# Layer normalisation's scale and shift moved from VectorE to ScalarE, with another order around Sinkhorn

**Trace summary.** One profiled execution on the slowest core, in us unless ns is written; L12 is line 12 of the kernel. 1 busy time (PEld: TensorE's weight loads), 2 busy tenths in 40 slices (PEclk: granted clock), 3 DMA queues, 4 the chain that ended last, 5 costly groups with the idle time before them and its releaser, 6 DMA issues.

```text
span 862.3 us, 14026 instructions
## 1 busy us (share of the span) xinstructions
PE 734.9 (85%) x2938; PEld 491.3 (57%) x2938; DVE 702.2 (81%) x3157; ACT 250.6 (29%) x476; POOL 426.7 (49%) x546
## 2 busy tenths in 40 slices
PE   5888988028999999869999999699999779899993
PEld 3763456026756757546567575475685437556751
DVE  7899999999997999889989998899989996821013
ACT  2251345013313415323134163230341023213300
POOL 3123364267049706691398056922890459457005
PEclk9998999557999999989999999899999959999998
DMA  8211042000030100030121000200010002001001
GB/s 249 93 36 64 0 145 76 0 0 1 2 110 26 62 1 2 1 98 0 39 96 61 1 0 0 99 1 13 26 62 2 1 1 98 1 12 38 1 0 49
DMA packets 20200, 33.80 MB, mean 39 GB/s; under 512 B 3976, under 2 KB 5128, under 8 KB 20128
## 3 DMA queue, kind: packets, MB, share of 16 engines
q1 hardware_dynamic: 20128, 33.06, 11.5%
HBM read 24.66 MB, written 8.39 MB: 38 GB/s over the span
## 4 chain that ended last, share of the span: by engine, by line
DVE 37%; PE 36%; issue 21%; DVEq 3%; ACT 1%; POOL 1%; DMA 0%; POOLq 0%; ACTq 0%
PE sb L531 17%; DVE x L1121 10%; PE ub L531 9%; PE rb L531 8%; DVE uv L1150 5%; DVE red L1149 3%; DVE uv L1145 3%; DVE red L1143 2%; DVE kt L1141 2%; DVE kt L1147 2%; DVEq L1157 2%; DVE bst L1227 1%; DVE z L1225 1%; PE tb L531 1%; DVE lz L1095 0%
## 5 line engine op out<-in xcount | busy, mean ns | idle before, releaser
L531 PE MATMUL sb<-dn,rT 128*128 128x512 f32 x512 | 233.9, 604 | 0.0
L1121 DVE SCALAR_TENSOR_TENSOR x<-h,coef,x 128x128 f32<-128x128 f32 x384 | 164.8, 474 | 5.4 <-issue 4.7
L360 POOL TENSOR_TENSOR held<-none 128x1 f32<-128x1 f32 x84 | 18.8, 224 | 297.0 <-DVE mv L1230 229.8
L531 PEld LDWEIGHTS sb<-dn,rT 128*128 128x128 f32 x512 | 96.7, 192 | 101.1 <-issue 98.6
L531 PE MATMUL ub<-x1T_hi,w_hi 128*128 128x512 f32 x256 | 74.2, 413 | 19.3 <-ACT rT L892 13.4
L1149 DVE TENSOR_REDUCE red<-kt 128x16 f32<-128x64 f32 (+1 forms) x356 | 82.4, 267 | 2.5 <-DVE red L1149 0.9
L531 PE MATMUL ub<-plus,x1T_lo 128*128 128x128 f32 x128 | 30.2, 364 | 58.2 <-ACT x1T_lo L765 29.3
L912 ACT ACTIVATE rts<-rb,rw 128x512 f32<-128x512 f32 x32 | 22.0, 687 | 186.7 <-PE rb L531 186.7
L1225 DVE TENSOR_TENSOR z<-sb,rts 128x512 f32<-128x512 f32 x32 | 21.5, 672 | 65.2 <-issue 45.4
L1150 DVE RECIPROCAL uv<-red 128x16 f32<-128x16 f32 (+1 forms) x356 | 71.7, 239 | 1.6
L1145 DVE RECIPROCAL uv<-red 128x16 f32<-128x16 f32 (+1 forms) x356 | 71.7, 239 | 0.0
(11 more groups left out here) (197 smaller groups left out, 1383.6 us busy)
## 6 DMA issues: line engine op xcount, KB each, us to landing
xin<-in_x_dram SPq DMA_DIRECT2D x32, 256.0 KB, 5.0
x<-in_x_dram SPq DMA_DIRECT2D x32, 256.0 KB, 2.7
out_dram<-x SPq DMA_DIRECT2D x32, 256.0 KB, 2.0
dn<-in_L_ffn_up_w_dram SPq DMA_DIRECT2D x1, 2048.0 KB, 10.1
dn<-in_L_ffn_down_w_dram SPq DMA_DIRECT2D x1, 2048.0 KB, 10.4
h<-in_L_cond_weight_dram SPq DMA_DIRECT2D x1, 1024.0 KB, 8.7
z<-in_L_ffn_fc_w_dram SPq DMA_DIRECT2D x2, 512.0 KB, 7.7
rT<-in_L_cond_weights_dram SPq DMA_DIRECT2D x4, 64.0 KB, 4.7
```

Source lines behind the costliest of these rows:

```text
L531: return nc.tensor.matmul(o, lhsT=l, rhs=r, start=start, stop=stop)
L1121: v.scalar_tensor_tensor(xs, src, c, xs, ALU.mult, ALU.add).then_inc(mix, 1)
```

**Starting point.**

- time, median of 3: 862.03 us
- profiled execution: 863.98 us, span 862.3 us
- busy: TensorE, VectorE, GpSimd, ScalarE: 734.9, 702.2, 426.7, 250.6 us
- mean granted TensorE clock: 0.934
- VectorE's quarter starts (first operation of `first`): 372.18 and 546.8 us
- mixing of a tile alone, GpSimd busy: 6.98 + 1.92 us
- mixing of a tile alone, GpSimd idle: 3.24 + 0.87 us

**Computes.**

```python
h = einsum('bct,bcd->bdt', x, W[condition])            # layer 0: a small matrix per batch entry
logits = rms_norm(h) @ W_res/W_pre/W_post.T + bases    # 24 per row
H_res = sinkhorn_log(res_logits, num_iters=50, tau=0.1)   # 4 x 4 per row
H_pre, H_post = softmax(pre_logits), softmax(post_logits)
y = einsum('btnc,btn->btc', streams(h), H_pre) @ W_branch
x = x + einsum('btij,btjc->btic', (1 - g) * I + g * H_res, streams(h)) + y * H_post
# layer 1
r = relu(x @ w_up) ** 2
s = r @ w_down + (sum of the two largest gate logits) * (x @ w_experts)
x = x + (s - mean(s)) * rsqrt(var(s) + 1e-5) * gamma + beta
```

**Modification.** ScalarE applies mean and inverse deviation to tiles 0 to 6 of a quarter, as one activation with a scale and a bias per row; tile 7 stays on VectorE. GpSimd computes the bias as well, so an inverse deviation takes four operations instead of two. ScalarE's first Sinkhorn exponentials move from the end of a quarter into the next quarter's up projection, and those of the absorption from chunk 1 to chunk 4. VectorE mixes tiles 4 and 5 alone, between the pieces of `first`, and interleaves units 0 and 1 with tiles 6 and 7; units 2 and 3 run alone. GpSimd splits the branch input in two and finishes tiles 4 and 5 ahead of the inverse deviations of tiles 6 and 7.

```diff
...
         rw = sb("rw", [P, NG, GT])
         bst = sb("bst", [P, 2, 6])
         mv = sb("mv", [P, 4, 2])
-        lnr = sb("lnr", [P, 2, 2])
+        lnr = sb("lnr", [P, 4, 4])
 
         x1rows = [x1T[1], x1T[0]]
 
...
         PARTS = ((0, 0), (1, 0), (0, 1))
         GATES_AT = 2
         BRANCH_AT = 4
-        ABSORB_AT = 1
+        ABSORB_AT = 4
         Z = 4
         POST, SMX, XP, COEF, AB = 11, 2, 6, 3, 3
 
...
             inverse_rms(0, L0T, 1)
             diagonals(1)
 
-            def branch_input(q, par):
-
-                pool.wait_ge(smx_ok, q + 1)
-                hold()
-                for n in range(NS):
+            def branch_input(q, par, streams=range(NS)):
+
+                if 0 in streams:
+                    pool.wait_ge(smx_ok, q + 1)
+                    hold()
+                for n in streams:
                     if n > 1:
                         pool.wait_ge(xp_st, XP * q + 2 * n - 1)
                         hold()
...
                         i.then_inc(xp_st if n < NS - 1 else xpre_ok, 1)
 
             def inverse_deviation(n, t):
-                if t > GT:
-                    pool.wait_ge(nrm_ok, n - 1)
+
+                s = t % 4
                 pool.wait_ge(ln_ok, n + 1)
                 hold()
-                pool.tensor_scalar(lnr[:, t % 2, 0:1], mv[:, t % 4, 1:2], LN_EPS, 1.0, ALU.add, ALU.mult).then_inc(dev_step, 1)
-                pool.wait_ge(dev_step, n + 1)
-                pool.tensor_tensor(lnr[:, t % 2, 1:2], lnr[:, t % 2, 0:1], mhalf[:, 0:1], ALU.pow).then_inc(dev_ok, 1)
+                pool.tensor_scalar(lnr[:, s, 0:1], mv[:, s, 1:2], LN_EPS, 1.0, ALU.add, ALU.mult).then_inc(dev_step, 1)
+                pool.tensor_scalar(lnr[:, s, 2:3], mv[:, s, 0:1], -1.0, 1.0, ALU.mult, ALU.mult).then_inc(dev_step, 1)
+                pool.wait_ge(dev_step, 3 * n + 2)
+                pool.tensor_tensor(lnr[:, s, 1:2], lnr[:, s, 0:1], mhalf[:, 0:1], ALU.pow).then_inc(dev_step, 1)
+                pool.wait_ge(dev_step, 3 * n + 3)
+                pool.tensor_tensor(lnr[:, s, 3:4], lnr[:, s, 2:3], lnr[:, s, 1:2], ALU.mult).then_inc(dev_ok, 1)
 
             def add_beta(t):
                 pool.tensor_tensor(x1[:, t, :], x1[:, t, :], betab[:, :], ALU.add).then_inc(beta_ok, 1)
...
                     last_stream(q, t, par)
                 inverse_deviation(n, 0)
                 add_beta(0)
-                finish(n, 0)
+                if more:
+                    branch_input(q + 1, 1 - par, range(0, 2))
                 inverse_deviation(n + 1, 1)
                 low_rows(q, 1)
+                finish(n, 0)
                 add_beta(1)
+                inverse_deviation(n + 2, 2)
                 finish(n + 1, 1)
                 if more:
-                    branch_input(q + 1, 1 - par)
-                for t in range(2, GT):
-                    inverse_deviation(n + t, t)
-                    add_beta(t)
-                    finish(n + t, t)
+                    branch_input(q + 1, 1 - par, range(2, NS))
+                add_beta(2)
+                inverse_deviation(n + 3, 3)
+                finish(n + 2, 2)
+                add_beta(3)
+                finish(n + 3, 3)
                 if prepares:
                     diagonals(q + 2)
                 for t in range(GT, QT):
...
                     low_rows(q + 1, 0)
                 elif more:
                     low_row(q + 1, GT - 1)
+                finish(n + 4, 4)
+                finish(n + 5, 5)
                 if prepares:
                     inverse_rms(q + 2, RING + LOOPT * (q + 1), 0)
                     inverse_rms(q + 2, RING + LOOPT * (q + 1), 1)
                 inverse_deviation(n + 6, 6)
-                finish(n + 4, 4)
                 inverse_deviation(n + 7, 7)
-                for t in range(GT + 1, QT):
-                    finish(n + t, t)
+                finish(n + 6, 6)
+                finish(n + 7, 7)
 
             with pool.Fori(0, NQ - 2) as q:
                 quarter(q, q % 2, True, True)
...
             def sink_first(q):
                 sink(q, 1, soft[:, :, :, :], soft[:, :, :, :], ACT.Exp)
                 sink(q, 2, kt[:, :, :, :], lzr[:, :, :, :], ACT.Exp)
+
+            def sink_kernel(q):
                 sink(q, 3, kep, lz[:, :, :, :], ACT.Exp)
 
             def sink_absorb(q):
...
                 sink(q, 5, kep, lz[:, :, :, :], ACT.Exp)
 
             sink_first(0)
+            sink_kernel(0)
             for l in range(LC):
                 out_of(N_G1 + l, gT[:, 0, l, :], PB[(N_G1 + l) % 4][:, :])
             for n, use in enumerate(SPLIT):
...
             branch_T(2 * L0T, 0)
             branch(2 * L0T, NG)
 
+            def normalise(q, t):
+
+                act.wait_ge(dev_ok, QT * q + t + 1)
+                nc.scalar.activation(z[:, t % 4, :], z[:, t % 4, :], ACT.Identity, bias=lnr[:, t % 4, 3:4],
+                                     scale=lnr[:, t % 4, 1:2]).then_inc(nrm_ok, 1)
+
             def quarter(q, ring, par, more, prepares):
                 for g in range(NG):
                     for c in range(IC):
...
                         if c == GATES_AT:
                             act.wait_ge(gate_ps, NG * q + g + 1)
                             copy(gts, RB[0:2 * NE, :]).then_inc(gT_ok, 1)
+                        if more and (g, c) == (0, 2):
+                            sink_first(q + 1)
+                        if more and (g, c) == (0, 4):
+                            sink_kernel(q + 1)
+                        if (g, c) == (1, 2):
+                            normalise(q, 2)
+                        if (g, c) == (1, 3):
+                            normalise(q, 3)
                         if more and (g, c) == (1, ABSORB_AT):
                             sink_absorb(q + 1)
                         if more and (g, c) == (1, BRANCH_AT):
...
                         act.wait_ge(sh_rd, n + 1)
                         nc.scalar.activation(rts[:, t % 2, :], RB[:, :], ACT.Copy,
                                              scale=rw[:, g, j:j + 1]).then_inc(rt_ok, 1)
+                        if j == GT - 1:
+                            normalise(q, g * GT)
                     if g == 0:
                         high_rows(q, 1)
-                        for j in range(GT):
+                        parts(q, 1, 0)
+                        normalise(q, 1)
+                        for j in range(1, GT):
                             parts(q, 1, j)
                 if prepares:
                     high_rows(q + 1, 0)
+                    normalise(q, GT + 1)
                     for j in range(GT):
                         parts(q + 1, 0, j)
-                    sink_first(q + 2)
                 elif more:
                     high_rows_and_parts(q + 1, 0)
+                    normalise(q, GT + 1)
+                else:
+                    normalise(q, GT + 1)
+                normalise(q, GT + 2)
 
             high_rows_and_parts(0, 0)
-            sink_first(1)
             with act.Fori(0, NQ - 2) as q:
                 quarter(q, RING + LOOPT * q, q % 2, True, True)
             quarter(NQ - 2, RING + LOOPT * (NQ - 2), (NQ - 2) % 2, True, False)
...
+            def first_scaled(q):
...
+            def first_columns(q):
...
+            def first_kernel(q):
...
                 v.tensor_scalar(coef[:, :, 0:16:NS + 1], coef[:, :, 0:16:NS + 1], gsig[:, 3:4], None, ALU.add).then_inc(coef_st, 1)
                 dve.wait_ge(coef_st, n + 3)
 
-            first(0)
+            first_scaled(0)
+            first_columns(0)
+            first_kernel(0)
             softmaxes(0)
             iterations(0, 0, 1)
             units(0, 0, ABSORB)
...
 
             def normalise(q, t):
                 dve.wait_ge(dev_ok, QT * q + t + 1)
+                dve.wait_ge(nrm_ok, QT * q + t)
                 hold()
-                v.tensor_scalar(z[:, t % 4, :], z[:, t % 4, :], mv[:, t % 4, 0:1], lnr[:, t % 2, 1:2],
+                v.tensor_scalar(z[:, t % 4, :], z[:, t % 4, :], mv[:, t % 4, 0:1], lnr[:, t % 4, 1:2],
                                 ALU.subtract, ALU.mult).then_inc(nrm_ok, 1)
 
             def quarter(q, par, more):
...
                         mixing(q + 1, t, 1 - par, RING + YT + LOOPT * q)
 
                 if more:
-                    first(q + 1)
+                    first_scaled(q + 1)
+                mixing(q, GT, par)
+                if more:
+                    first_columns(q + 1)
+                mixing(q, GT + 1, par)
+                if more:
+                    first_kernel(q + 1)
+                routing(q, 0)
+                if more:
                     iterations(q + 1, 0, 1)
-                early(0, GT)
-                early(1, GT + 1)
-                routing(q, 0)
-                early(2, GT + 2)
-                early(3, GT + 3)
+                early(0, GT + 2)
+                early(1, GT + 3)
                 norm(q, 0)
                 if more:
                     softmaxes(q + 1)
```

(53 more changed lines are left out.)

**Effect.** Change in run time: +1.9%.

The kernel after takes 878.27 us (median of 4 runs, 877.48 to 880.61) against 861.58 us before (861.11 to 865.2), ratio 1.0189 with a 95% interval of 1.0155 to 1.0223: 16.7 us more, where 867 us (846 to 877) was forecast. The profiled execution of after took 877.48 us with a span of 875.8 us, 13.5 us over the span before; the two profiled executions stand closer than the medians, since before's was one of its slower runs and after's its fastest.

The account below looks back on a forecast made before the run. The prediction took VectorE to close the loop, with TensorE also near its limit. To 862 us it added 6.4 us for boundary delays and subtracted 1.7 us for the tail: 867 us, range 846 to 877.

Parts of the forecast that it names:

- VectorE closes the loop: Across quarters: VectorE, carrying the next quarter's Sinkhorn iterations and mixing, sets the pace; TensorE started earlier should only wait longer.
- TensorE's two stalls: At two quarter boundaries: the change removes 6.81 us stalls and slow matmuls, 17 us in all, but little of it counts.
- the other side, 845 us: Rival: VectorE's loop has slack and TensorE's stall was on the path, so both stalls come through: 845 us; faster 0.36.
- VectorE's stage: VectorE ahead of the mixing: normalisations leave, uninterleaved Sinkhorn units and tiles mixed alone cost more; zero, give or take 2 us.
- The boundary costs 2.7 us at two boundaries: Two quarter boundaries: two GpSimd finishes and longer deviations ahead of tile 7's deviation delay VectorE about 2.7 us each.
- The boundary of the third quarter costs 1 us: Third boundary: the same GpSimd work ahead of tile 7's deviation delays VectorE by 1 us.
- The tail gains 1.7 us: At the kernel's end: fewer finishes are left, so the tail gains about 1.7 us.

**Why the prediction had the direction right and the size wrong.**

The main cause of the 16.7 us is the new order around Sinkhorn, not the move of the normalising to ScalarE. With Sinkhorn's order put back on VectorE and ScalarE and everything else of the change kept, the kernel takes 862.6 us, as before (861.6). With the order put back in the first of the four quarters only, it takes 867.4 us: 10.9 of the 16.7 us come through that quarter.

What happens in it: TensorE's up projection goes in chunks of 128 columns, which ScalarE empties one by one. The change hangs ScalarE's first Sinkhorn exponentials on chunks 2 and 4 of the first group of tiles. It hangs the absorption (VectorE folds Sinkhorn's factors into the matrix, by way of a logarithm and an exponential of ScalarE) on chunk 4 of the second group, where it stood at chunk 1. In the next quarters TensorE starts 5 us ahead of VectorE, so those chunks are nearly done when VectorE asks: its one long wait for a Sinkhorn result is 3.1 us there (3.4 before). In the first quarter TensorE starts its up projection 3.8 us behind VectorE (200.27 against 196.45 us), and VectorE waits 5.4, 2.2 and 5.2 us for ScalarE's Sinkhorn results and 2.4 us for a tile: 15.2 us, where the kernel before waited 6.6. The absorption begins 93.0 us after the quarter's start instead of 81.6, the coefficients come 9.8 us later, and the quarter takes 189.6 us instead of 176.2. That the order costs this in the first quarter is shown by the runs; that it is TensorE's late start there which makes it cost more than later is read from the trace, and no run gave that quarter a lead.

The new place of the absorption and the new head (`first` cut in pieces with two tiles mixed between them, its exponentials later) need each other: with only the head put back in that quarter the kernel takes 875.4 us (the absorption still waits for chunk 4, 8.06 us), and with only the absorption moved back to chunk 1, in all quarters, 892.2 us (ScalarE stands 8.27 us). The Trainium skill, page "PSUM — Partial Sum Buffer", section "Engine vs sequencer instructions", says that the queues of ScalarE, VectorE and GpSimd are strictly first in, first out. The trace agrees: ScalarE's logarithm goes out at 289.16 us, right behind the square of chunk 4, and in the run with the absorption at chunk 1 the copies behind the waiting logarithm kept TensorE idle for 5.16 us.

Step by step:

- **VectorE closes the loop, so TensorE's two stalls of 6.81 us, some 17 us with their slow matmuls, bring little.** True from the second quarter on. The stalls (6.81 and 6.64 us) are gone and TensorE starts its next quarter 5 us ahead of VectorE, but it waits 11.03 us for the mixed tiles at each of the first two boundaries in place of 1.8. This is also why the other side, 845 us, did not come: what TensorE gained went into the wait for VectorE's mixing. In the first quarter it is not true: there VectorE waits for TensorE's chunks.
- **VectorE's stage comes out at zero, give or take 2 us.** This is the step that failed. In the second quarter it holds: the mixing of the next quarter's first four tiles ends 1.3 us later after `first` (162.1 against 160.8). In the first quarter it ends 10.1 us later (172.5 against 162.4). The sum counted operations that VectorE gains and loses, and VectorE's busy time did stay the same (156.8 against 157.2 us); it left out that VectorE would wait for ScalarE at the new places, and that the first quarter starts without the lead that the others have. Of the absorption's move from chunk 1 to chunk 4 it said nothing.
- **The boundary costs 2.7 us at two boundaries, because GpSimd runs two finishes ahead of tile 7's deviation.** The size was about right: from the end of that mixing to VectorE's next quarter 16.5 us in place of 13.7 at the second boundary, and 3.3 us more at the first. The reason is one of two that stand side by side. GpSimd works without a gap until tile 7's deviation is done. And TensorE, after its wait of 11.03 us, ran at a granted clock of 0.50, that is 1.2 GHz: the transposes of two tiles began 4.5 us apart instead of 2.4, and tile 7's sum came 2.1 us later. At the second boundary VectorE normalised tile 7 13.3 us after the mixing. With only the finishes put back behind the deviations that was 12.9 us (and the kernel took 882.8 us, since the finishes then stand in the way of the next quarter's mixing); with only Sinkhorn's order put back, where TensorE kept its clock, 13.4; with both put back 11.0, and 10.5 in the kernel before. So each of the two fills the boundary alone, and the finishes cost 2.4 us only where TensorE is not late.
- **The boundary of the third quarter costs 1 us.** It gained 1.1 us: from the end of the mixing to VectorE's next tile it took 12.6 us in place of 13.7. Tile 7 was normalised 3.3 us later, but a wait of 4.25 us behind it went.
- **The tail gains 1.7 us.** Mis-sized: it gained 3.8 us behind the last quarter's first routing (117.5 against 121.3), or 2.5 us counted from that quarter's first mixing.

For the three quarters 6.4 us were forecast and 16.9 came (13.5, 4.1 and -0.7), 10.1 of them in the first quarter up to the end of the mixing. So that the direction came out right is in the main luck: the larger part of the loss is one that the forecast did not have. About 6 us of the loss stay when the first quarter is put right; then the second takes 184.1 us in place of 178.6. Its absorption comes 87.4 us after the start in place of 83.5, with TensorE at a granted clock of 0.50 for 6.8 us behind a wait of 4.04 us. So it is not settled how much each later quarter would cost by itself.

**What to carry to other kernels.**

A quarter of a software pipeline read in the middle need not hold for the first one: ask for each new dependency between engines whether the one waited for has its lead already, and sum the first pass by itself. When an operation goes into another engine's in-order stream, price the wait for what stands ahead of it there, not only its own duration. And two halves of a reordering may be useless or worse apart, so a run with one of them undone doesn't tell what it costs.

**What the hardware showed that was not expected.**

A short wait of TensorE is sometimes followed by half the clock and sometimes not. TensorE behind a wait of 2.45 us, in the run with Sinkhorn's order and the finishes as before:

```profile
358.29 1.11 PE L545 MATMUL ub<-plus,x1T_lo 128*128 128x128 f32 x4 [2.45 <-ACT x1T_hi L779]
...
360.06 3.72 PE L545 MATMUL sb<-dn,rT 128*128 128x512 f32 x4
```

and behind one of 2.46 us at the same place, with Sinkhorn's order alone as before:

```profile
361.87 0.66 PE L540 MATMUL ub<-plus,x1T_lo 128*128 128x128 f32 x4 [2.46 <-ACT x1T_hi L774]
...
362.92 1.93 PE L540 MATMUL sb<-dn,rT 128*128 128x512 f32 x4
```

The granted clock is 0.50 in the first stretch and 1.00 in the second, so the same four matmuls took 1.11 us or 0.66, and the four behind them 3.72 or 1.93.

The same twelve mixing operations of VectorE took 3.24 us with GpSimd idle, 4.72 us where GpSimd began its own share of the quarter's mixing 2.0 us after the quarter's start, and 6.04 us where it began it after 4.9 us. The Trainium skill, page "SBUF — State Buffer", section "SBUF: two separate sides", says that a VectorE operation with two inputs in SBUF and a GpSimd operation that reads SBUF share one pair of ports under an exclusive lock, held for a whole instruction. These durations agree with it in direction; no run here shows the lock itself.
